# Rows of q and k in scratch memory 10 KB apart in place of 8 KB, in a conditioned transformer block

## The edit

The scratch tensor gets a dimension of five slots of 2 KB in place of two times two: q high, q low, k high, k low, and one slot that nothing writes or reads. So a row (one feature of two heads' groups, 8 KB of data) begins 10 KB behind the row before it, and the tensor grows from 8 to 10 MB. The store writes slots 0 to 3 of each row. A load reads slot `2 * w + part`, 16 x 4 pieces of 2 KB; its pieces were 8 KB apart along a head's features and 256 KB apart along e, and are now 10 KB and 320 KB apart. The instructions, their order, their sizes and SBUF are unchanged.

```diff
+SLOTS = 5
...
-        qk_scr = nc.dram_tensor("qk_scr", (B, NE, RT, DH, 2, 2, G * P), FP32).ap()
+
+        qk_scr = nc.dram_tensor("qk_scr", (B, NE, RT, DH, SLOTS, G * P), FP32).ap()
...
-                sp.dma_start(qk_scr[b].rearrange("e r d w h n -> (e r d) (w h n)"),
+                sp.dma_start(qk_scr[b, :, :, :, 0:4].rearrange("e r d s n -> (e r d) (s n)"),
                              parts(b)[:, :, :, :, :].rearrange("p w h g n -> p (w h g n)").bitcast(FP32))\
...
-                                     qk_scr[b, :, r, :, w, part].rearrange("e d n -> d e n")).then_inc(stacked[b % 2], 16)
+                                     qk_scr[b, :, r, :, 2 * w + part].rearrange("e d n -> d e n")).then_inc(stacked[b % 2], 16)
```

## The program it belongs to

```python
# adapter: Wd_b, Wu_b per sequence from h_lang
down = relu(einsum('bld,bnd->bln', x, Wd_b) + bd)
x = x + einsum('bln,bdn->bld', down, Wu_b) + bu
# block
h = _layernorm(x) * g1[:, None, :] + b1[:, None, :]
qkv = h @ W_qkv.T + b_qkv
q, k, v = jnp.split(qkv, 3, axis=-1)          # each to (B, NH=16, P=256, DH=16)
scores = jnp.einsum('bhqd,bhkd->bhqk', q, k) / math.sqrt(DH)
attn = jax.nn.softmax(scores, axis=-1)
o = jnp.einsum('bhqk,bhkd->bhqd', attn, v)
x = res1 + (o @ W_o.T + b_o) * a1[:, None, :]
h = _layernorm(x) * g2[:, None, :] + b2[:, None, :]
x = res2 + (_gelu_tanh(h @ W_f1.T + b_f1) @ W_f2.T + b_f2) * a2[:, None, :]
```

## Baseline

| | us |
|---|---|
| median of 3 runs | 339.92 (339.49 to 340.74) |
| profiled execution, its own time | 340.44 |
| its span in the trace | 338.6 |
| TensorE busy (PE) | 307.7 (91% of the span) |
| VectorE, ScalarE, GpSimd busy | 209.3, 207.2, 105.9 |
| store `qk_scr<-qk_parts`, 1024 KB, issue to landing | 7.4 (median of 7) |
| loads `q_stack`, `k_stack`, 128 KB each, issue to landing | 4.8, 5.1 (medians of 48) |

### Its profile

One profiled execution on the slowest core, in us unless ns is written; L12 is line 12 of the kernel. 1 busy time (PEld: TensorE's weight loads), 2 busy tenths in 40 slices (PEclk: granted clock), 3 DMA queues, 4 the chain that ended last, 5 costly groups with the idle time before them and its releaser, 6 DMA issues.

```text
span 338.6 us, 6716 instructions
## 1 busy us (share of the span) xinstructions
PE 307.7 (91%) x2644; PEld 237.7 (70%) x2644; DVE 209.3 (62%) x418; ACT 207.2 (61%) x416; POOL 105.9 (31%) x98
## 2 busy tenths in 40 slices
PE   0499888997899999999999999999999999999996
PEld 0132226886678857769868878977977977967995
DVE  0022225875599786786786787686787777721753
ACT  0232114556375794659768777777886886886661
POOL 4000054653253290380431332233233143143220
PEclk9979999999799999999999999999999999999999
DMA  6999999949999406926526515516606501001010
GB/s 245 426 421 421 421 388 409 415 131 145 367 150 292 169 7 117 282 67 96 64 75 101 77 64 100 90 61 101 94 27 132 95 8 57 2 5 62 1 33 31
DMA packets 18624, 52.89 MB, mean 156 GB/s; under 512 B 2961, under 2 KB 5649, under 8 KB 15137
## 3 DMA queue, kind: packets, MB, share of 16 engines
q1 hardware_dynamic: 18592, 52.47, 54.2%
HBM read 41.82 MB, written 10.50 MB: 155 GB/s over the span
## 4 chain that ended last, share of the span: by engine, by line
PE 69%; DMA 13%; ACT 6%; DVE 6%; issue 2%; SPq 2%; POOL 1%; ACTq 0%; DVEq 0%; POOLq 0%
PE PS L951 34%; PE PS L1151 9%; PE PS L1133 7%; DMA ring<-wdelta_in 6%; PE PS L1109 5%; PE PS L1253 4%; DMA k_stack<-qk_scr 3%; DMA base<-base_in 2%; DMA qk_scr<-qk_parts 2%; PE PS L982 2%; ACT h2T_hi L489 2%; PE PS L1161 2%; SPq L262 1%; PE PS L975 1%; PE PS L989 1%
## 5 line engine op out<-in xcount | busy, mean ns | idle before, releaser
L777 DVE TENSOR_REDUCE negmax<-PS 128x2 f32<-128x512 f32 x128 | 82.4, 686 | 18.9 <-PE PS L1109 16.3
L646 ACT ACTIVATE probs<-PS 128x512 f32<-128x512 f32 x128 | 69.5, 598 | 29.4 <-PE PS L1133 28.6
L367 POOL TENSOR_TENSOR rs<-ve,neghalf 128x2 f32<-128x2 f32 x16 | 13.8, 863 | 90.8 <-DVE ve L712 90.3
L951 PE MATMUL PS<-wf_hi,g_hi 128*128 128x256 f32 x128 | 38.8, 303 | 0.0
L951 PE MATMUL PS<-h2T_hi,wf_hi 128*128 128x256 f32 x124 | 38.1, 308 | 0.0
L1253 PE MATMUL PS<-ring,hbd 128*32 128x512 f32 x128 | 26.5, 698 | 11.9 <-DMA base<-base_in 11.4
L951 PE MATMUL PS<-wf_lo,g_hi 128*128 128x256 f32 x128 | 36.2, 283 | 0.0
L951 PE MATMUL PS<-wf_hi,g_lo 128*128 128x256 f32 x128 | 36.1, 282 | 0.0
L951 PE MATMUL PS<-h2T_lo,wf_hi 128*128 128x256 f32 x124 | 34.9, 282 | 0.0
L951 PE MATMUL PS<-h2T_hi,wf_lo 128*128 128x256 f32 x124 | 34.9, 281 | 0.0
L1151 PE MATMUL PS<-probs,v_all 128*32 128x256 f32 x512 | 34.3, 385 | 0.2 <-ACT probs L646 0.2
(11 more groups left out here) (139 smaller groups left out, 667.1 us busy)
## 6 DMA issues: line engine op xcount, KB each, us to landing
ring<-wdelta_in SPq DMA_DIRECT2D x15, 1024.0 KB, 17.4
qk_scr<-qk_parts SPq DMA_DIRECT2D x7, 1024.0 KB, 7.4
q_stack<-qk_scr SPq DMA_DIRECT2D x48, 128.0 KB, 4.8
k_stack<-qk_scr SPq DMA_DIRECT2D x48, 128.0 KB, 5.1
wf_f<-wf_in SPq DMA_DIRECT2D x2, 1024.0 KB, 14.8
a<-a_scr SPq DMA_DIRECT2D x8, 256.0 KB, 3.2
out<-X SPq DMA_DIRECT2D x7, 256.0 KB, 2.5
ring<-wdelta_in SPq DMA_DIRECT2D x2, 512.0 KB, 19.6
```

Source lines behind the costliest of these rows:

```text
L367: pool.tensor_tensor(rs[:, :], ve[:, :], neghalf[:, :], ALU.pow).then_inc(rs_ready, 1)
L646: act.activation(probs[s % 2][:, j].rearrange("p t q -> p (t q)"), bank(S_BANKS[n % 3]), ACT.Exp, scale=DH ** -0.5).then_inc(exp_done, 1)
L777: dve.tensor_reduce(negmax[:, :, r * NE * G + e * G + g], bank2(banks[n % len(banks)]), AX.X, ALU.max, negate=True).then_inc(sm_read, 1)
L951: m = pe.matmul(out_, lhs[a], rhs[c], start=first and i == 0 and a == c == 0, stop=last and i == n - 1 and a == 1, **kw)
```

## Measured

The kernel now needs 0.51% less time.

| | before | after |
|---|---|---|
| median, us | 339.91 (17 runs) | 337.71 (17 runs) |
| range, us | 338.16 to 341.88 | 336.82 to 341.21 |
| ratio, 95% interval | | 0.9949 (0.9926 to 0.9972) |
| profiled execution: span, us | 338.6 | 335.8 |
| first stack loads: first issue to last landing, us | 14.1 | 13.1 |

What follows compares the result with a forecast made beforehand. Only the first sequence's store and loads were taken to lie on the path, with TensorE's 3.1 us wait as the most to regain. Terms: 339.9 + 0 + 0 = 339.9 us; predicted 339.8 us, between 336.8 and 341.0.

Steps and rivals of the forecast that it cites:

- the rival: First sequence's loads: 10 KB spreads pieces meeting in memory, k_stack lands some 3 us sooner, 336.8 us; chance of faster 0.24.
- the half per cent that had the largest chance: Whole kernel: measured time within half a per cent of the time before, chance 0.66.
- Step 1: Between first projections and attention: only the first sequence's store and loads lie on the path; later loads are issued early.
- Step 2: First sequence's loads: the 8 KB pitch does not hold them to 135 to 138 GB/s, so 0 us.
- Step 3: First sequence's store to scratch, 7.37 us: it writes whole rows of 8 KB in both kernels, so 0 us.
- Step 4: TensorE's wait for k_stack at L1109: its 3.1 us are all that faster transfers could give back there.
- The other rival: First store or loads slower by a tenth of 7.37 + 8.97 us, paid in full: 341.5 us; chance of slower 0.10.

## Review

### Why the prediction of no change was off, and where it held

The forecast was 339.8 us, no change, between 336.8 and 341.0. Measured were 337.71 us, 2.1 us below the forecast and inside the range, whose lower end was the rival's time and not the reasoning of the forecast. The ratio of 0.9949 lies just outside the half per cent that had the largest chance, and its interval (0.9926 to 0.9972) reaches into it. The range held, and the mechanism was in part wrong.

**Main cause.** The loads that bring q and k back from scratch memory take less of the DMA engines' time when the rows lie 10 KB apart. Over the whole kernel the median load lands after 4.3 us (q) and 4.7 us (k) in place of 4.8 and 5.1 us. At the first sequence, the only place where TensorE waits for them, the twelve loads end 13.1 us after the first issue. The same tensor of 10 MB with rows still 8 KB apart had 14.1 us there and a time of 339.41 us, ratio 0.9999 to the kernel before. With 10 KB for the first sequence alone the kernel took 338.12 us, ratio 0.9942, which is the gain of the full change (0.9949) within the intervals. A pitch of 16 KB took 339.45 us, ratio 1.0002: a gap alone is not enough. The difference of 1.0 us at the first sequence is that of single executions: of four kernels with rows 8 KB apart three had 14.1, 14.1 and 14.8 us there, and one whose blocks of 16 rows lay 160 KB apart had 13.5 us. The medians over 48 loads are steadier: 4.7 to 4.8 us (q) and 5.1 to 5.2 us (k) in every kernel whose rows lay 8 or 16 KB apart and whose loads wrote 16 neighbouring partitions.

**Step 1: only the first store and its loads count. It held within the noise.** The kernel with 10 KB for the first sequence alone shows it, and so do the traces: from the first write of `qk_late`, a late sequence's q and k, on VectorE to the end, the kernels before and after need 225.2 and 225.3 us. In single traces that mark came at 111.14 us with the first sequence alone and at 110.54 us with all; whether these 0.6 us are more than scatter, the times of 338.12 and 337.71 us do not say.

**Step 2: the pitch is not what holds the loads, so the term for it is 0. This step failed.** The reasoning was half right. The main limit is the 16 neighbouring partitions that a load writes: with every third of 48 partitions, at the old pitch, the median `k_stack` load landed after 3.3 us, and the kernel took 337.12 us. From that candidate I concluded that the pitch costs nothing, because loads of x with pieces at the same 8 KB distance ran at 369 GB/s or more. But those differ in where they write and in what else is read beside them, so they bounded the pitch's cost only for themselves. The stack loads moved 135 and 138 GB/s at 8 KB and 143 and 149 GB/s at 10 KB in the same stretches. Over the 1.5 MB of twelve loads these rates make some 0.8 us, and the measured difference from first issue to last landing was 1.0 us. The term should have been about -1 us for the loads, not 0.

**Step 3: the store costs the same. It held, against first sight.** In the two profiles the first store took 7.37 and 6.77 us, but three kernels with the old pitch had 6.68, 6.62 and 6.59 us. The difference is scatter of one execution.

**Step 4: the wait of 3.1 us is all that faster transfers can give back. The total stayed inside it, but the price behind it was wrong.** Against the kernel with the larger tensor at the old pitch, whose first store was as quick, the first row maxima started 0.96 us sooner and the span was 2.1 us shorter (335.8 against 337.9 us): time did not come back one for one with the wait. Two things hang on the wait that its row does not show. First, in the profile of the kernel before, TensorE had half clock from 86.1 to 89.5 us after standing still; after, it kept the full clock, and the way from the first row maxima to the next `X` (VectorE's sum) fell from 11.87 to 11.03 us. Second, the same queue carries the store of the second sequence right behind the loads. In the changed kernel it landed at 89.6 us; with the larger tensor at the old pitch, the loads of the second sequence, which wait for that store, were issued at 90.90 us against 89.61 us.

**How much is the clock?** A part, and the smaller one. The mean granted clock of an execution was 0.998 or more in 12 of 17 executions of the changed kernel, with a median of 337.47 us. It was so in 19 of the 47 executions of the kernel before that were timed beside the experiments, with a median of 338.87 us. So 1.4 us of the gain are there at full clock on both sides. The other 28 executions of the kernel before had 339.58 us, and the changed kernel falls into that case less often; an estimate from these medians leaves some 0.8 of the 2.2 us to the clock. The spare matmuls fit this: with 24 of them in the wait, at the old pitch, the kernel took 338.86 us, as the kernel before does at full clock, though its ratio of 0.9981 (0.9960 to 1.0002) does not stand clear of 1. At 16 KB the profiled execution kept the full clock too and nothing was gained, since the DMA queue ended the chain. In the traces the first write of `qk_late` started at 112.61 us with the spare matmuls and at 112.41 us at 16 KB, against 112.71 us at 8 KB with half clock. Both chains, TensorE's and the queue's, end within 0.3 us of each other without the 10 KB, and faster loads shorten both. That is how 1 us off the loads can be worth 2 us at the end.

**The rival.** Told as the strongest other way was a wait that is gone and 336.8 us. It was right in its direction, and too large in its first size: the loads came 1 us sooner, not 3. Its reason, pieces read side by side that meet at 8 KB, fits the run at 16 KB but was not shown. That the total of 337.71 us still lies near it comes from the second chain and the clock. The other rival, a tenth more for store and load and 341.5 us, lay outside the stated range; nothing of it was seen.

**What stays open.** No run shows which part of the memory the pieces meet in, or whether they meet at all; nor is it settled whether the 8 KB between neighbouring rows or the 256 KB along e count. The Trainium skill, "DMA: Bandwidth & Descriptors", "Latency and other measured facts", reports copies that slow down at row pitches of a large power of two, 2 MiB and more, and a pad of 4 KiB that restored the full rate at 4 MiB, with the aliasing of memory channels as an inference. Here the pitches are 8 and 16 KB and the median load lands some 8 to 12% later than at 10 KB, so these runs show a small effect in the same direction well below those pitches. Whether the clock would be worth more with the queue out of the way was not tried.

### What to carry to other kernels

A wait row gives the time that one engine stood; what a faster transfer gives is not that time one for one. Here first row maxima that started 0.96 us sooner came with a span 2.1 us shorter. Look at what stands behind the same transfer in its queue, and at the clock after the wait, and price the chain that takes over. For rows in scratch memory that are read back piecewise, try a pitch off the power of two: a pad of a quarter row needed no instruction and gave half a per cent here; 10 KB is the only such pitch that was measured. Spreading the partitions that a load writes made the loads much faster (3.3 in place of 5.1 us) and the kernel about as fast as the pad did (337.12 us), as each issue took longer. Judge a transfer's gain by medians over many of them, or by a control kernel: one store differed by 0.8 us between executions, and the first twelve loads by 0.7 us. And compare executions with the same granted clock before the gain is put down to the transfers alone.

### What the runs showed of the hardware

- Loads of 2 KB pieces at 8 KB pitch with sixteen neighbouring partitions as the target moved 128 to 138 GB/s with the DMA engines full; every third of 48 partitions gave up to 211 GB/s with the engines at 0.77, for an issue of 595 ns in place of 426 ns. The Trainium skill, "SBUF — State Buffer", "Door 1: The DMA port swizzle", puts partitions 0 to 15 on 4 of 16 ports at some 27 GB/s each. That the wider target is faster agrees with it; the 128 to 138 GB/s, of loads that write partitions below and above 64 in turn, are more than an estimate of 4 times 27, 108 GB/s.
- The pitch of the rows read, 8 or 16 KB against 10 KB, changed the median load by 0.4 to 0.5 us of some 5 us.
- A store whose scratch side begins with a dimension of 8 in place of 128 left the DMA engines idle for more than half of the time at its end (busy 0.38): the first loads were issued 9.6 us after the store in place of 7.4 us, and the kernel took 355.39 us.
- In the profiles of these kernels TensorE got half clock after a wait of 3.1 us and after one of 2.4 us, and kept the full clock after waits of 1.5, 1.9 and 2.1 us.
